# Score tiles issued ahead of their use in two attention loops, and x loaded in one batch

**Profiler page.** How to read it: one execution, slowest core, us unless ns; L and a number is a source line. 1 busy time by engine, 2 the same in 40 slices (tenths; PEclk the granted TensorE clock), 3 DMA queues, 4 the chain that set the end, 5 groups by cost and what they waited for, 6 DMA issues and landing times.

```text
span 7868.3 us, 43589 instructions; the slowest of 8 cores (7798.3 to 7868.3 us)
## 1 busy us (share of the span) xinstructions
PE 3371.9 (43%) x11072; PEld 1157.9 (15%) x11072; DVE 2260.6 (29%) x3909; ACT 898.4 (11%) x1807; POOL 1257.3 (16%) x1884
## 2 busy tenths in 40 slices
PE   1944444444444443422222136764522223056761
PEld 0300010010011000111111012222101111022220
DVE  1322222222222221544444210101634444101112
ACT  1011111111111111101111110000101111200000
POOL 1300010010001002000000246462000000354640
PEclk9755555555555555755555568887755555578885
DMA  5300000000000002120000045354020000155443
GB/s 144 48 0 0 0 22 0 0 22 0 0 0 22 0 0 75 27 48 0 0 0 0 34 59 52 35 52 85 0 48 0 0 0 5 40 61 54 34 53 128
DMA packets 407906, 226.96 MB, mean 29 GB/s; under 512 B 347026, under 2 KB 363410, under 8 KB 407666
## 3 DMA queue, kind: packets, MB, share of 16 engines
q0 software_dynamic: 249984, 93.07, 11.7%
q1 hardware_dynamic: 128882, 59.79, 3.1%
q10 hardware_dynamic: 28800, 71.32, 2.7%
HBM read 220.54 MB, written 50.33 MB: 34 GB/s over the span
## 4 chain that ended last, share of the span: by engine, by line
PE 34%; DVE 25%; issue 10%; ACT 10%; DMA 9%; POOL 8%; SPq 3%; DVEq 1%; ACTq 1%; POOLq 0%
PE psum L588 8%; PE psum L572 7%; PE psum L1150 6%; POOL arena L67 5%; DVE arena L581 5%; PE psum L1193 4%; ACT arena L585 4%; ACT arena L931 3%; DVE arena L602 3%; DVE arena L922 2%; DVE arena L925 2%; DMA arena<-arena 2%; PE psum L958 2%; PE psum L943 2%; PE psum L911 2%
## 5 line engine op out<-in xcount | busy, mean ns | idle before, releaser
L1150 PE MATMUL psum<-arena 128*128 128x512 bf16 (+1 forms) x2816 | 756.2, 434 | 842.9 <-DMA arena<-w1a_f 752.3
L588 PE MATMUL psum<-arena 128*65 128x512 bf16 x1024 | 621.9, 607 | 1051.9 <-DVE arena L581 592.2
L581 DVE TENSOR_SCALAR arena<-psum 128x512 bf16<-128x512 f32 x512 | 354.1, 692 | 1582.7 <-PE psum L572 1576.0
L572 PE MATMUL psum<-arena 64*128 64x512 bf16 x1024 | 617.9, 603 | 1.0 <-DVE arena L501 1.0
L943 PE MATMUL psum<-arena 128*128 128x128 bf16 x1120 | 160.0, 302 | 1042.6 <-DVE arena L937 1042.6
L585 ACT ACTIVATE arena<-psum 128x512 bf16<-128x512 f32 x512 | 305.7, 597 | 2445.2 <-PE psum L572 2445.2
L1150 PEld LDWEIGHTS psum<-arena 128*128 128x128 bf16 (+1 forms) x2816 | 299.6, 109 | 1299.5 <-issue 1068.7
L639 POOL TENSOR_TENSOR arena<-arena 128x1024 f32<-128x1024 f32 x16 | 37.5, 2343 | 2508.5 <-DVE arena L635 2506.7
L776 PE MATMUL psum<-arena 128*128 128x512 bf16 x768 | 259.4, 509 | 401.4 <-DVE arena L784 141.9
L67 POOL DMA_DIRECT2D arena<-w1a_f x704 | 373.6, 538 | 354.1 <-PE psum L1150 277.5
L1171 DVE SCALAR_TENSOR_TENSOR arena<-psum,arena 128x1024 bf16<-128x1024 f32 x88 | 112.9, 1283 | 1057.6 <-ACT arena L1165 1057.6
(11 more groups left out here) (118 smaller groups left out, 3145.6 us busy)
## 6 DMA issues: line engine op xcount, KB each, us to landing
arena<-w_f POOLq DMA_DIRECT2D x88, 256.0 KB, 10.4
arena<-w1a_f POOLq DMA_DIRECT2D x672, 32.0 KB, 2.2
arena<-w1g_f POOLq DMA_DIRECT2D x672, 32.0 KB, 2.2
arena<-x ACTq DMA_DIRECT2D x32, 512.0 KB, 3.7
arena<-scr_xn ACTq DMA_DIRECT2D x32, 512.0 KB, 7.0
scr_xn<-arena ACTq DMA_DIRECT2D x16, 512.0 KB, 14.5
scr_tp<-arena POOLq DMA_DIRECT2D x32, 256.0 KB, 15.6
scr_s<-arena SPq DMA_DIRECT2D x16, 512.0 KB
```

Source lines behind the costliest of these rows:

```text
L572: ev_mm = r.op("tensor", lambda e, kc=kc, kp=kp, t=t, c=c, sp=sp: e.matmul(ps_sc[sp][:, 0:512], kT3[kp:kp + 64, kc, t * 128:(t + 1) * 128] ...
L581: ev_ev = r.op("vector", lambda e, sp=sp: e.tensor_scalar(ws3[:, sp, :], ps_sc[sp][:, 0:512], 0.0, None, ALU.max), inc="vE")
L588: r.op("tensor", lambda e, h=h, t=t, sp=sp, up=up: e.matmul(ps_u[up][0:65, 0:512], va3[:, t, 65 * h:65 * h + 65], ws3[:, sp, :], start=(t ...
L1150: r.op("tensor", lambda e, i=i, k=k, nch=nch, psAG=psAG, scol=scol, rows=rows: e.matmul(psAG[0:rows, nch * 512:(nch + 1) * 512], w1b3[:, i ...
```

**Old kernel.**

| what | value |
|---|---|
| time before, median of 2 runs | 7859.92 us (7856.98 to 7862.86) |
| the profiled execution: its time, its span | 7870.03 us, 7868.3 us |
| spans of the 8 cores | 7798.3 to 7868.3 us |
| busy share PE, DVE, ACT, POOL | 43%, 29%, 11%, 16% |
| score matmuls and AV matmuls of p1 (L572, L588), busy | 617.9 and 621.9 us |
| idle of PE before L588, until an eviction | 1051.9 us |
| DMA, mean rate | 29 GB/s |

**Reference program.**

```
xn = layernorm(x)
# s: ReLU attention, 16 heads of 64, over all 2048 keys
scores = q @ k.T / 8
w = relu(scores); attn = w / (sum(w) + 1e-6)
s = layernorm(xn + (attn @ v) @ w_out + b_out) * gamma + beta
# g: two layers on z = xn, each:
#   windowed softmax attention, 8 heads of 64, a query sees itself and 512 keys before it
z = z + softmax(mask(q @ k.T)) @ v @ wo
z = z + (a * gelu(g)) @ w2 + b2          # a, g = layernorm(shift(z)) @ w1 + b1, 2 x 2730 wide
x = x + s * silu(g)
```

**Change tried.** In p0 all 16 loads of x are issued first, and one wait for all of them stands ahead of the statistics. In p1 three score banks and three staging buffers take the place of two, and the scores of tile t+2 are issued ahead of the AV matmul of tile t. In p2 the body of a tile is cut into three functions, and scores, softmax and normalization of tile i+1 are issued ahead of the transposes and AV of tile i; the small column buffer is doubled.

```diff
@@ p0
         for t in range(NT):
-            ev = r.dma_b("scalar", "bA0", xt[:, t, :], dr["x"][t * 128:(t + 1) * 128, :])
-            r.wait("scalar", ev)
+            r.dma_b("scalar", "bA0", xt[:, t, :], dr["x"][t * 128:(t + 1) * 128, :])
+        r.wait("scalar", r.marker("bA0"))
+        for t in range(NT):
@@ p1
-        wst = self.alloc("wst", 2 * 512, BF16)
+        wst = self.alloc("wst", 3 * 512, BF16)
...
-        ps_sc = [self.P.alloc(f"sc{i}", 1) for i in range(2)]
+        ps_sc = [self.P.alloc(f"sc{i}", 1) for i in range(3)]
...
-                for t in range(NT):
-                    sp = t % 2
+                ev_evs = [None] * NT
+
+                def emit_scores(t, sp):
                     r.wait("tensor", sc_guard[sp])
...
-                    r.wait("tensor", ev_ev)
+
+                def emit_av(t, sp):
+                    r.wait("tensor", ev_evs[t])
...
                     sc_guard[sp] = r.marker("tE")
                     ws_guard[sp] = sc_guard[sp]
+
+                emit_scores(0, 0)
+                emit_scores(1, 1)
+                for t in range(NT):
+                    if t + 2 < NT:
+                        emit_scores(t + 2, (t + 2) % 3)
+                    emit_av(t, t % 3)
@@ p2
-        cols = self.alloc("cols", 8, F32)
+        colsb = self.alloc("cols", 8, F32)
+        cols = colsb.rearrange("p (b c) -> p b c", b=2)
...
-        for h in range(HF):
+        tiles = [(h, a) for h in range(HF) for a in range(NT)]
...
+        def s_scores(i):
...
+            nm_ev[i] = r.op("vector", lambda e, par=par, W=W: e.tensor_scalar(
...
+        def s_transp(i):
...
+            r.wait("tensor", nm_ev[i])
...
+            tT_ev[i] = r.op("vector", lambda e, par=par, W=W: e.tensor_copy(
...
+        def s_av(i):
...
+            r.wait("tensor", tT_ev[i])
...
+        s_scores(0)
+        for i in range(len(tiles)):
+            if i + 1 < len(tiles):
+                s_scores(i + 1)
+            s_transp(i)
+            s_av(i)
```

More of the change, by code:

```diff
@@ L520, in p1 @@
         wout_ev = r.marker("bG0")
-        wst = self.alloc("wst", 2 * 512, BF16)
-        ws3 = wst.rearrange("p (b c) -> p b c", b=2)
+        wst = self.alloc("wst", 3 * 512, BF16)
+        ws3 = wst.rearrange("p (b c) -> p b c", b=3)
         oT = self.alloc("oT", 2 * 8 * 512, BF16)
@@ L539, in p1 @@
         ps_at = self.P.alloc("at", 2)
-        sc_guard = [None, None]
-        ws_guard = [None, None]
+        sc_guard = [None, None, None]
+        ws_guard = [None, None, None]
         u_guard = [None, None]
@@ L568, in p1 @@
                 r.wait("tensor", u_guard[up])
-                for t in range(NT):
-                    sp = t % 2
+                ev_evs = [None] * NT
+                def emit_scores(t, sp):
                     r.wait("tensor", sc_guard[sp])
-                    ev_mm = r.op("tensor", lambda e, kc=kc, kp=kp, t=t, c=c, sp=sp: e.matmul(
+                    ev_mm = r.op("tensor", lambda e, kc=kc, kp=kp, t=t, sp=sp, c=c: e.matmul(
                         ps_sc[sp][:, 0:512],
@@ L580, in p1 @@
                     if eng == "vector":
-                        ev_ev = r.op("vector", lambda e, sp=sp: e.tensor_scalar(
+                        ev_evs[t] = r.op("vector", lambda e, sp=sp: e.tensor_scalar(
                             ws3[:, sp, :], ps_sc[sp][:, 0:512], 0.0, None,
@@ L584, in p1 @@
                     else:
-                        ev_ev = r.op("scalar", lambda e, sp=sp: e.activation(
+                        ev_evs[t] = r.op("scalar", lambda e, sp=sp: e.activation(
                             ws3[:, sp, :], ps_sc[sp][:, 0:512], AF.Relu), inc="aE")
-                    r.wait("tensor", ev_ev)
+                def emit_av(t, sp):
+                    r.wait("tensor", ev_evs[t])
                     r.op("tensor", lambda e, h=h, t=t, sp=sp, up=up: e.matmul(
@@ L687, in p1 @@
         r.fence()
+        for i in range(3):
+            self.P.free(f"sc{i}")
         for i in range(2):
-            self.P.free(f"sc{i}")
             self.P.free(f"u{i}")
@@ L898, in p2 @@
         identv = self.B["ident"]
-        for h in range(HF):
-            kc, kp = h // 2, (h % 2) * 64
[L902 to L967, removed]
@@ new lines, in p2 @@
+        tiles = [(h, a) for h in range(HF) for a in range(NT)]
+        nm_ev = [None] * len(tiles)
+        tT_ev = [None] * len(tiles)
+        def s_scores(i):
+            h, a = tiles[i]
+            kc, kp = h // 2, (h % 2) * 64
+            wmax = min(a, 4)
+            W = (wmax + 1) * 128
+            k0 = a - wmax
+            par = i % 2
+            r.wait("tensor", pssc_guard[par])
+            nleft, off = W, 0
+            while nleft > 0:
+                n = min(512, nleft)
+                r.op("tensor", lambda e, kc=kc, kp=kp, a=a, k0=k0, off=off, n=n, par=par: e.matmul(
+                    ps_sc[par][:, off:off + n],
+                    qfT3[kp:kp + 64, kc, a * 128:(a + 1) * 128],
+                    kfT3[kp:kp + 64, kc, k0 * 128 + off:k0 * 128 + off + n],
+                    start=True, stop=True, tile_position=(kp, 0)),
+                    inc="tE" if n == nleft else None)
+                off += n
+                nleft -= n
+            mm = r.marker("tE")
+            r.wait("vector", mm)
+            r.wait("vector", msc_guard[par])
+            pssc_guard[par] = r.op("vector", lambda e, par=par, W=W: e.scalar_tensor_tensor(
+                msc3[:, par, 0:W], ps_sc[par][:, 0:W], 1.0,
+                mkv[:, 640 - W:640], ALU.mult, ALU.add), inc="vE")
+            r.opc("vector", lambda e, par=par, W=W: e.reduce_max(
+                cols[:, par, 0:1], msc3[:, par, 0:W], axis=AX.X))
+            ev_neg = r.op("vector", lambda e, par=par: e.tensor_scalar(
+                cols[:, par, 1:2], cols[:, par, 0:1], -1.0, None, ALU.mult), inc="vE")
+            r.wait("scalar", ev_neg)
+            r.wait("scalar", attn_guard[par])
+            ev_ex = r.op("scalar", lambda e, par=par, W=W: e.activation(
+                attn3[:, par, 0:W], msc3[:, par, 0:W], AF.Exp,
+                bias=cols[:, par, 1:2], accum_out=cols[:, par, 2:3]), inc="aE")
+            msc_guard[par] = ev_ex
+            r.wait("vector", ev_ex)
+            r.opc("vector", lambda e, par=par: e.reciprocal(
+                cols[:, par, 3:4], cols[:, par, 2:3]))
+            nm_ev[i] = r.op("vector", lambda e, par=par, W=W: e.tensor_scalar(
+                attn3[:, par, 0:W], attn3[:, par, 0:W], cols[:, par, 3:4], None,
+                ALU.mult), inc="vE")
@@ new lines, in s_transp @@
+        def s_transp(i):
+            h, a = tiles[i]
+            wmax = min(a, 4)
+            W = (wmax + 1) * 128
+            par = i % 2
+            r.wait("tensor", nm_ev[i])
+            r.wait("tensor", pstp_guard[par])
+            for j in range(wmax + 1):
+                r.op("tensor", lambda e, par=par, j=j: e.transpose(
+                    ps_tp[par][:, j * 128:(j + 1) * 128],
+                    attn3[:, par, j * 128:(j + 1) * 128],
+                    identv[:, 0:128]),
+                    inc="tE" if j == wmax else None)
+            attn_guard[par] = r.marker("tE")
+            r.wait("vector", attn_guard[par])
+            r.wait("vector", atT_guard[par])
+            tT_ev[i] = r.op("vector", lambda e, par=par, W=W: e.tensor_copy(
+                atT3[:, par, 0:W], ps_tp[par][:, 0:W]), inc="vE")
+            pstp_guard[par] = tT_ev[i]
@@ new lines, in s_av @@
+        def s_av(i):
+            h, a = tiles[i]
+            kc, kp = h // 2, (h % 2) * 64
+            wmax = min(a, 4)
+            k0 = a - wmax
+            par = i % 2
+            r.wait("tensor", pso_guard[par])
+            r.wait("tensor", tT_ev[i])
+            for j in range(wmax + 1):
+                kt = k0 + j
+                r.op("tensor", lambda e, h=h, kt=kt, j=j, par=par, wmax=wmax: e.matmul(
+                    ps_o[par][0:64, 0:128], v3[:, kt, 64 * h:64 * h + 64],
+                    atT3[:, par, j * 128:(j + 1) * 128],
+                    start=(j == 0), stop=(j == wmax)),
+                    inc="tE" if j == wmax else None)
+            atT_guard[par] = r.marker("tE")
+            r.wait("vector", atT_guard[par])
+            pso_guard[par] = r.op("vector", lambda e, kp=kp, kc=kc, a=a, par=par: e.tensor_copy(
+                of3[:, kc, a * 128:(a + 1) * 128][kp:kp + 64, :],
+                ps_o[par][0:64, 0:128]), inc="vE")
```

**Forecast.** TensorE's in-order waits in the ReLU attention and VectorE's in the windowed attention were taken as the bound: 7860 - 870 - 240 = 6750 us at the present clock, 6320 at full clock; predicted 6630 us, range 6380 to 6810.

**After the run.** The kernel now needs 13.8% less time.

| what | before | after |
|---|---|---|
| time, median | 7860.17 us (7841.04 to 7898.55) | 6780.03 us (all but one execution 6749.00 to 6810.25) |
| ratio after / before | | 0.8617, 95% interval 0.8595 to 0.8640 |
| profiled execution: span of the slowest core | 7868.3 us | 6778.1 us |
| ReLU attention, first to last score matmul, core 0 | 372.7 to 3025.8: 2653.1 us | 328.4 to 2104.1: 1775.7 us |
| windowed attention, layer 0, first to last score matmul, core 0 | 3487.7 to 4337.7: 850.0 us | 2564.8 to 3306.2: 741.4 us |

The kernel became 13.8% faster, by 1087 us (7860.17 x 0.1383). One execution of the kernel after, 6903.07 us, ran in a slower state of the chip, with a lower granted clock on one half of its cores, and is not in the ratio.

What follows compares the result with a forecast made beforehand.

Steps and rivals of the forecast that it cites:

- The tile falls to about 1.29 us: ReLU attention: 13 of a head's 15 steps go from 2.10 to 1.29 us, the last two to 0.54 us.
- 870 us in 64 heads: ReLU attention: taking the eviction trip off TensorE's path saves 13.6 us a head, 870 us in 64 heads.
- VectorE loses only its wait for the transposes: Windowed attention: this wait goes, 121.8 us a layer, some 240 us in two layers; waits for exponentials and AV stay.
- The loads of x count as zero: Start of the kernel: issuing the loads of x earlier was counted as saving nothing.
- A denser TensorE gets a higher clock for part of each head: ReLU attention: TensorE's clock, 0.51 before, was expected to rise for part of each head, giving 6630 us.
- the sum of 6750 us: Whole kernel with TensorE's clock unchanged at 0.51: 7860 - 870 - 240 = 6750 us.
- the 0.85 of the feed-forward stage: Granted clock of a denser TensorE in the feed-forward stage, cited beside the 0.51 assumed for the sum.
- the 0.8 us a tile and the 6320 us forecast for the full clock: ReLU attention at TensorE's full clock: an estimated 0.8 us a tile, and 6320 us for the whole kernel.
- The other side: Windowed tiles delayed behind the next exponential beyond the saving, TensorE's self-wait as long as the eviction trip: 7900 us; slower 0.01.

**Why the prediction was right, and where it missed.**

The kernel went from 7860.17 to 6780.03 us, ratio 0.8617 (0.8595 to 0.8640). The forecast was 6630 us, range 6380 to 6810; the measured time lies inside, 30 us under the upper end. The main cause is the order of the instructions on TensorE in the ReLU attention. Before, each AV matmul waited for the ReLU eviction of the score tile computed right before it, and the next score matmul stood behind that wait: 2.10 us a tile, 1051.9 us of idle TensorE. With scores issued ahead a tile takes 1.30 us. With this loop alone changed the kernel took 0.8872 of the time before, which is 82% of the gain; with every eviction run twice in the new loop the tile stayed at 1.30 us and the kernel took 0.8713 of the time before, so the eviction no longer counts inside a head.

1. *The tile falls to about 1.29 us, bound by a score matmul that waits for the AV matmul right in front of it.* Right: 1.30 us. The spacing to the AV matmul is 0.51 us (0.54 forecast), and the AV matmul's 0.64 us with a hand-over of 0.15 make 0.79 (0.75 forecast). That this wait is real was shown by issuing the AV matmul first: the tile then took 1.10 us and the attention 1687.0 us in place of 1775.7. Its reason was misread: the forecast says that the AV matmul has read the bank that the score matmul refills, but it reads the staging buffer, and the bank is read by the eviction. The score matmul waits because the kernel's guard for the bank names the AV matmul.
2. *870 us in 64 heads.* Right: 877.4 us on core 0 (2653.1 to 1775.7), 13.7 us a head.
3. *In the windowed attention VectorE loses only its wait for the transposes, 240 us in two layers.* Right in kind, some 10% high: layer 0 lost 108.6 us and layer 1 109.1. That wait fell from 121.8 to 14.4 us in the layer; the waits for AV (124.5 us before, 124.6 after) and for the exponential (158.6 and 158.3 us) stayed.
4. *The loads of x count as zero.* Nearly: 12 us on core 0. The first statistics now wait until 37.4 us for all the loads, and then run almost without pauses.
5. *A denser TensorE gets a higher clock for part of each head, which takes some 120 us off the sum of 6750 us.* This step failed, and it is why the likeliest value, 6630 us, was 150 us low. TensorE's busy share in the loop rose from 48% to 73%, and the granted clock stayed at 0.50 to 0.52, the level of 1.2 GHz; with the AV matmuls first it was busy 75% of a stretch (225.96 of 300 us) at 0.50. The forecast had taken the 0.85 of the feed-forward stage as a sign of what a busy TensorE gets; but that stage had its 0.85 at a busy share of 69% (275.89 of 400 us), less than this loop had at 0.50, so the two loops differ in more than their busy share. No run kept this loop at a higher clock past its first tiles, so the 0.8 us a tile and the 6320 us forecast for the full clock stay untested estimates. Without the step the forecast was 6750 us against 6780.
6. *The other side: VectorE held up by the next tile's exponential, and a self-wait as long as the eviction trip, 7900 us.* Neither came. The exponential costs VectorE the same 158 us as before, and the self-wait was worth 0.20 us a tile where the AV matmul had stood idle 0.9 to 1.0 us for its eviction.

The third score bank, which the change took with it, is not what hides the eviction: with two banks and one tile ahead the tile took 1.29 us, and the kernel 0.8690 of the time before. The third bank and the second tile ahead that it allows shorten the end of each head, by 1.3 us, 84.8 us in all.

Two things stay open. Why the clock doesn't rise in this loop, no run here separated. And no run set the guard of the score bank to the eviction in place of the AV matmul, which might bring the 0.20 us a tile without the longer end of a head that came with issuing the AV matmul first.

**What to carry to other kernels.**

Where an in-order engine waits for another engine's answer to the instruction it has just issued, putting one more tile of independent work in between can take the round trip off the path; ask how long the trip is (here 1.62 us from the start of a score matmul to that of its AV matmul) and how much time one tile gives (1.82 us), before spending buffers on a second. Then look at which guard stands behind the new order: a guard that names the engine's own latest instruction makes it wait for its own end, 0.20 us a tile here, and it may name a later instruction than the buffer's last reader. Take the clock of a new stage as the one that the stage has now, unless a run of that very loop shows another.

**What the runs showed of the hardware.**

The clock falls at the start of the loop, right behind a stretch at the full clock. The timeline of core 0 of the kernel after, at the hand-over from the projection to the ReLU attention:

```profile
321.65 5.77 PE L494 MATMUL psum<-arena 128*128 128x512 bf16 x26
...
328.44 0.81 PE L574 MATMUL psum<-arena 64*128 64x512 bf16 x3 [1.02 <-DVE arena L502]
...
329.76 0.38 PE L592 MATMUL psum<-arena 128*65 128x512 bf16 x1 [0.52 <-DVE arena L583]
...
330.29 0.37 PE L574 MATMUL psum<-arena 64*128 64x512 bf16 x1
...
331.22 0.38 PE L592 MATMUL psum<-arena 128*65 128x512 bf16 x1 [0.55 <-ACT arena L587]
...
331.74 0.48 PE L574 MATMUL psum<-arena 64*128 64x512 bf16 x1
...
332.94 0.58 PE L574 MATMUL psum<-arena 64*128 64x512 bf16 x1
```

TensorE had run the projection's matmuls almost without a gap (97.49 of the 100 us from 180 to 280), at a granted clock of 1.00; it then paused for 1.02, 0.52 and 0.55 us between the first tiles, and the score matmul went from 0.37 us at 330.29 to 0.58 us at 332.94 and stayed there, at a granted clock of 0.50 (336 to 360 us). The Trainium skill (TensorE: Matmul & The Clock Gate, section "Part 1: The HAM clock gate") has the lower level, 1.2 GHz, as the default which activity releases; the 0.50 before and after agree with the two levels, and in this loop the release didn't come.

In the kernel before, the projection ran at a granted clock of 0.81 on cores 0 and 1 and at 0.98 to 1.00 on cores 2 to 7 (180 to 280 us); the same matmuls took 0.437 us on core 0 and 0.379 us on core 3 in the median. The same section of that page tells of a limiter to 13/16, 81.2%, that takes a whole die. The figure agrees; that cores 2 and 3 of the same die ran at 0.98 and 1.00 doesn't. It is worth some 30 us on those two cores (from the first projection matmul to the first score matmul core 0 took 203.2 us, and 172.1 us in the kernel after, where its clock was 1.00) and comes from no line of the change.
